# Routing tiles of a mixture of experts mapped in four phases instead of three

**Profile.** One profiled execution on the slowest core, in us unless ns is written; L12 is line 12 of the kernel. 1 busy time (PEld: TensorE's weight loads), 2 busy tenths in 40 slices (PEclk: granted clock), 3 DMA queues, 4 the chain that ended last, 5 costly groups with the idle time before them and its releaser, 6 DMA issues.

```text
span 788.8 us, 12280 instructions
## 1 busy us (share of the span) xinstructions
PE 658.5 (83%) x3092; PEld 489.9 (62%) x3092; DVE 616.0 (78%) x1776; ACT 538.9 (68%) x1531; POOL 508.0 (64%) x464
## 2 busy tenths in 40 slices
PE   2132787999999999999799999988776998979992
PEld 1020665877878778778578767775454665646661
DVE  2998988889999999999979967977589866453244
ACT  4454444677988788888468778766878776647772
POOL 3887799798796996977846334554124265676563
PEclk9999999999999999999989999999989999989996
DMA  7601575867667657587278676316012131223276
GB/s 225 224 1 55 137 183 136 172 164 144 163 140 162 136 138 163 141 136 169 81 134 188 161 142 154 85 48 226 22 48 86 44 105 53 74 78 86 85 206 205
DMA packets 91781, 100.60 MB, mean 128 GB/s; under 512 B 8497, under 2 KB 67153, under 8 KB 91585
## 3 DMA queue, kind: packets, MB, share of 16 engines
q1 hardware_dynamic: 85856, 86.71, 45.0%
q0 software_dynamic: 5856, 13.12, 5.2%
HBM read 66.36 MB, written 33.44 MB: 127 GB/s over the span
## 4 chain that ended last, share of the span: by engine, by line
PE 39%; POOL 20%; DVE 20%; issue 10%; ACT 10%; DMA 1%; SPq 0%; POOLq 0%; DVEq 0%; ACTq 0%
POOL av_l L2061 10%; PE bank L668 5%; POOL zl_l L2067 5%; PE bank L669 5%; PE bank L675 5%; PE bank L595 4%; POOL planes L2120 3%; PE bank L909 3%; ACT terms L1865 3%; PE bank L727 2%; PE bank L728 2%; PE bank L729 2%; DVE sc_l L1052 2%; PE bank L929 2%; DVE osum_l L1093 1%
## 5 line engine op out<-in xcount | busy, mean ns | idle before, releaser
L2067 POOL TENSOR_TENSOR zl_l<-z_l,zh_l 128x512 fp32r<-128x512 f32 x128 | 165.0, 1292 | 102.7 <-ACT zh_l L1815 98.3
L1865 ACT ACTIVATE terms<-bank,w_out_l 128x128 f32<-128x128 f32 x512 | 164.3, 505 | 48.2 <-PE bank L729 46.5
L668 PE MATMUL bank<-zh_l,wqkvhi_l 128*128 128x512 f32 x384 | 157.8, 411 | 7.3 <-ACT zh_l L1815 5.8
L2061 POOL TENSOR_TENSOR av_l<-sc_l,kd_l 128x512 f32<-128x512 f32 x126 | 151.3, 1223 | 18.3 <-ACT sc_l L1757 11.0
L669 PE MATMUL bank<-zh_l,wqkvlo_l 128*128 128x512 f32 x384 | 155.1, 404 | 0.0
L675 PE MATMUL bank<-zl_l,wqkvhi_l 128*128 128x512 f32 x384 | 114.3, 406 | 10.2 <-POOL zl_l L2067 10.0
L2120 POOL DMA_INDIRECT planes<-res_l,dest_l x71 | 69.3, 976 | 65.0 <-ACT res_l L1982 33.1
L1815 ACT ACTIVATE zh_l<-z_l 128x512 fp32r<-128x512 f32 x128 | 85.2, 666 | 34.1 <-DVE z_l L1206 24.7
L1206 DVE TENSOR_TENSOR z_l<-bank,w_all_l 128x512 f32<-128x512 f32 x128 | 87.0, 681 | 7.2 <-POOL zl_l L2067 4.6
L668 PEld LDWEIGHTS bank<-zh_l,wqkvhi_l 128*128 128x128 f32 x384 | 74.4, 194 | 28.0 <-issue 10.7
L675 PEld LDWEIGHTS bank<-zl_l,wqkvhi_l 128*128 128x128 f32 x384 | 70.5, 190 | 33.1 <-POOL zl_l L2067 17.7
(11 more groups left out here) (302 smaller groups left out, 1420.7 us busy)
## 6 DMA issues: line engine op xcount, KB each, us to landing
w_all_l<-w_rows SPq DMA_DIRECT2D x128, 256.0 KB, 3.6
sorted<-zero_row SPq DMA_DIRECT2D x30, 585.0 KB, 7.9
xs_l<-sorted SPq DMA_DIRECT2D x71, 65.0 KB
pw_rows<-pw_row_l SPq DMA_DIRECT2D x32, 128.0 KB, 2.7
pw_l<-pw_rows SPq DMA_DIRECT2D x8, 512.0 KB
parts_l<-planes SPq DMA_DIRECT2D x8, 512.0 KB, 4.9
w_ff_l<-in_w_ff SPq DMA_DIRECT2D x8, 384.0 KB, 6.7
xT_l<-in_xT SPq DMA_DIRECT2D x8, 256.0 KB, 4.1
```

The source lines that it names most:

```text
L668: e.matmul(bank[i], wqkv[0][:, k, i, :], zh[n % RING], start=k == 0, stop=False)
L1865: e.activation(terms[four // 2][:, :, n % 8], ob[:, col(i)], ACT.Copy, bias=0.0, scale=w_out[b % 2][:, j, n:n + 1]).then_inc(*out_act.up(b ...
L2061: e.tensor_tensor(dst, p, v, ALU.mult).then_inc(*av_made.up(av_count(b, n)[0], "av"))
L2067: e.tensor_tensor(zl[n % RING], z[n % 3], zh[n % RING].bitcast(F32), ALU.subtract).then_inc(*z_split.up(n, "z"))
```

**Starting point.**

| what | value |
|---|---|
| median of three runs | 788.58 us (787.87 to 792.46) |
| profiled execution | 790.62 us, span 788.8 us |
| TensorE (PE) busy | 658.5 us, 83% |
| VectorE (DVE) busy | 616.0 us, 78% |
| ScalarE (ACT) busy | 538.9 us, 68% |
| GpSimd (POOL) busy | 508.0 us, 64% |
| indirect transfers to `sorted` (L2107) | 64, about 0.98 us each |
| indirect transfers to `planes` (L2120) | 71, 0.98 us each |
| gate and up product (L909) | 142 matmuls, 0.61 us each |

**Computes.**

```python
logits = xf @ router_w.T
routing = softmax(logits)
top_w, top_i = top_k(routing, 2)
top_w = top_w / sum(top_w)
g = einsum('nd,ehd->neh', xf, w_gate)
u = einsum('nd,ehd->neh', xf, w_up)
h = silu(g) * u
y = einsum('neh,edh->ned', h, w_down)
out = einsum('ned,ne->nd', y, combine)      # combine: top_w at top_i, else 0
x = x + out
```

**Modification.** The phases begin after blocks 2, 4, 6 and 7, for 17, 16, 16 and 22 tiles. The tiles' first slot stays 150. The third map now has two levels, as the last one had (full tiles of the early blocks first, then others), and the count of where the early six blocks end is made by itself after block 5. The rows of blocks 3 and 7, which were sorted two transfers per slot in four slots, are sorted one per slot in eight like the others. The loads of the first six blocks' results start two slots later.

```diff
@@ -33,12 +33,11 @@
     return -(-(2 * blocks * BLK - E1 * (P - 1)) // P)
 
 
-LAST_BLOCKS = (3, 5, 7)
+LAST_BLOCKS = (2, 4, 6, 7)
 MTILES = 2 * NBLK * BLK // P + E1 - 1
-UPTO = (0, full_tiles(4), full_tiles(6), MTILES)
-PHASE_TILES = [UPTO[k + 1] - UPTO[k] for k in range(3)]
-EARLY_BLOCKS = LAST_BLOCKS[1] + 1
-REST = 2 * EARLY_BLOCKS * BLK // P + E1 - 1 - UPTO[2]
+UPTO = (0, full_tiles(3), full_tiles(5), full_tiles(7), MTILES)
+PHASE_TILES = [UPTO[k + 1] - UPTO[k] for k in range(4)]
+EARLY_BLOCKS, REST = 6, E1
 SORTED_ROWS = E1 * EXPERT_ROWS + 14 * P
 PAD_ROWS = MTILES * P
 ROW = P + 2
...
@@ -156,8 +155,8 @@
 GATHER, CLEARS = (2, 3, 5, 6), 30
 
 TILES_AT = 150
-LOAD_A = TILES_AT + UPTO[2] + REST + 5
-ADD_A, ADD_B = LOAD_A + 4, TILES_AT + MTILES + 4
+LOAD_A = TILES_AT + UPTO[3] + REST + 5
+ADD_A, ADD_B = LOAD_A + 3, TILES_AT + MTILES + 4
 FIRST, END = XS, TILES_AT + MTILES + 8
 
 
...
@@ -451,12 +450,15 @@
     pick_dve = signal("pick_dve", *numbered("rl", ("top", 4), ("idx", 4), "diff", "pick", "chosen", "marks",
                                             "before", "places", "place", "filled", "pos"))
     weights_dve = signal("weights_dve", "w0", "w1")
-    maps = [signal("map_first", "counts", "tiles", "full", "fresh", "sum", "first", "offset",
-                   "steps", "reached", "segment", "jumped", "base", "tile", "row", "e", "left", "took", "reach"),
-            signal("map_second", "over", "ends", "end", "counts", "tiles", "full", "fresh", "sum", "first", "offset", "steps", "reached",
-                   "segment", "jumped", "base", "tile", "row", "e", "left", "took", "reach"),
-            signal("map_last", "counts", "tiles", "more", "end", "fresh", "sum", "first", "behind", "offset", "steps",
+    mapped = ["counts", "tiles", "full", "fresh", "sum", "first", "offset", "steps", "reached", "segment", "jumped",
+              "base", "tile", "row", "e", "left", "took", "reach"]
+    maps = [signal("map_first", *mapped), signal("map_second", *mapped),
+            signal("map_third", "counts", "tiles", "full", "least", "more", "fresh", "sum", "first", "behind", "offset",
+                   "steps", "reached", "segment", "level", "jumped", "base", "tile", "row", "e", "left", "took", "both",
+                   "reach"),
+            signal("map_last", "counts", "tiles", "more", "full", "fresh", "sum", "first", "behind", "offset", "steps",
                    "reached", "segment", "level", "jumped", "base", "tile", "row", "e")]
+    ends_dve = signal("ends_dve", "over", "ends", "end")
     xs_turned = signal("xs_turned", "t")
     xs_copied = signal("xs_copied", "t")
     gated = signal("gated", "t")
...
@@ -1464,7 +1466,9 @@
             if b > 0:
                 w.wait_ge(*s.at(b - 1, "filled"))
             if b - 1 in LAST_BLOCKS:
-                w.wait_ge(*(maps[LAST_BLOCKS.index(b - 1)].at(0, "counts")))
+                w.wait_ge(*maps[LAST_BLOCKS.index(b - 1)].at(0, "counts"))
+            if b == EARLY_BLOCKS:
+                w.wait_ge(*ends_dve.at(0, "over"))
             w.wait_ge(*y_pe.at(b, "rank"))
             e.tensor_tensor(before, ranks_of(b, 0, TILES).rearrange("p (t n) -> p t n", t=TILES),
                             across(filled, E1), ALU.add).then_inc(*s.up(b, "before"))
...
@@ -1494,34 +1498,49 @@
             yield True
             w.wait_ge(*s.at(0, done))
 
+        def early_ends():
+
+            w.wait_ge(loaded["p2"], 16)
+            w.wait_ge(*pick_dve.at(EARLY_BLOCKS - 1, "filled"))
+            w.wait_ge(*maps[1].at(0, "full"))
+            yield from count_tiles(ends_dve, before_first, "over", "ends")
+            e.tensor_tensor(early_end, n_tiles, first_tile, ALU.add).then_inc(*ends_dve.up(0, "end"))
+            yield True
+
         def map_tiles(phase):
 
             s, n, levels = maps[phase], PHASE_TILES[phase], 1 + phase // 2
             start, middle, end = (reach[:, k, 0:E1] for k in range(3))
             w.wait_ge(loaded["p2"], 16)
-            if phase == 2:
-                w.wait_ge(*out_dve.at(NBLK - 1, "whole3"))
             w.wait_ge(*pick_dve.at(LAST_BLOCKS[phase], "filled"))
             if phase > 0:
                 w.wait_ge(*maps[phase - 1].at(0, "reach"))
-            if phase == 1:
-                yield from count_tiles(s, before_first, "over", "ends")
-                e.tensor_tensor(end, n_tiles, first_tile, ALU.add).then_inc(*s.up(0, "end"))
-                yield True
-                w.wait_ge(*s.at(0, "end"))
             if phase < 2:
                 yield from count_tiles(s, first_row, "counts", "tiles")
                 e.tensor_tensor(middle, n_tiles, first_tile, ALU.add).then_inc(*s.up(0, "full"))
                 yield True
                 w.wait_ge(*s.at(0, "full"))
+            elif phase == 2:
+                w.wait_ge(*out_dve.at(NBLK - 1, "whole3"))
+                w.wait_ge(*ends_dve.at(0, "end"))
+                yield from count_tiles(s, first_row, "counts", "tiles")
+                e.tensor_tensor(end, n_tiles, first_tile, ALU.add).then_inc(*s.up(0, "full"))
+                yield True
+                w.wait_ge(*s.at(0, "full"))
+                e.tensor_tensor(middle, early_end, end, ALU.min).then_inc(*s.up(0, "least"))
+                yield True
+                w.wait_ge(*s.at(0, "least"))
+                e.tensor_tensor(middle, middle, start, ALU.max).then_inc(*s.up(0, "more"))
+                yield True
+                w.wait_ge(*s.at(0, "more"))
             else:
                 yield from count_tiles(s, before_first, "counts", "tiles")
-                e.tensor_tensor(middle, end, start, ALU.max).then_inc(*s.up(0, "more"))
+                e.tensor_tensor(middle, early_end, start, ALU.max).then_inc(*s.up(0, "more"))
                 yield True
                 w.wait_ge(*s.at(0, "more"))
-                e.tensor_tensor(end, n_tiles, first_tile, ALU.add).then_inc(*s.up(0, "end"))
+                e.tensor_tensor(end, n_tiles, first_tile, ALU.add).then_inc(*s.up(0, "full"))
                 yield True
-                w.wait_ge(*s.at(0, "end"))
+                w.wait_ge(*s.at(0, "full"))
             e.tensor_tensor(n_left[:, 0:levels, :], reach[:, 1:1 + levels, 0:E1], reach[:, 0:levels, 0:E1],
                             ALU.subtract).then_inc(*s.up(0, "fresh"))
             yield True
...
@@ -1534,14 +1553,14 @@
             e.tensor_reduce(starts[:, 0:levels, :], tile_sum[:, 0:levels], AX, ALU.add).then_inc(*s.up(0, "first"))
             yield True
             w.wait_ge(*s.at(0, "first"))
-            if phase == 2:
+            if levels == 2:
                 e.tensor_scalar(starts[:, 1, :], starts[:, 1, :], starts[:, 0, E1:E1 + 1], None, ALU.add).then_inc(
                     *s.up(0, "behind"))
                 yield True
                 w.wait_ge(*s.at(0, "behind"))
             k = E1 if phase < 2 else 2 * (E1 + 1)
             firsts, bases = (t.rearrange("p a b -> p (a b)")[:, 0:k] for t in (starts, reach[:, 0:2, :]))
-            ts, hit, ix = tile_iota[:, 0:n], reached[:, 0:n, :] if phase < 2 else reached_last, tile_ix[:, :, 0:n]
+            ts, hit, ix = tile_iota[:, 0:n], reached[:, 0:n, :] if phase < 2 else reached_last[:, 0:n, :], tile_ix[:, :, 0:n]
             e.tensor_tensor(jumps[:, 1:k + 1], bases, firsts, ALU.subtract).then_inc(*s.up(0, "offset"))
             yield True
             w.wait_ge(*s.at(0, "offset"))
...
@@ -1574,16 +1593,21 @@
             e.tensor_scalar(tile_expert[phase], ix[:, 0, :], -1.0, float(E1 - 1), ALU.add, ALU.min).then_inc(
                 *s.up(0, "e"))
             yield True
-            if phase < 2:
-                took = steps[:, 0:E1]
-                e.tensor_scalar(took, starts[:, 0, 0:E1], -1.0, float(n), ALU.mult, ALU.add).then_inc(*s.up(0, "left"))
+            if phase < 3:
+                took = tile_sum[:, 0, 0:levels, :]
+                e.tensor_scalar(took, starts[:, 0:levels, 0:E1], -1.0, float(n), ALU.mult, ALU.add).then_inc(
+                    *s.up(0, "left"))
                 yield True
                 w.wait_ge(*s.at(0, "left"))
-                e.scalar_tensor_tensor(out=took, in0=took, scalar=0.0, in1=n_left[:, 0, :], op0=ALU.max,
+                e.scalar_tensor_tensor(out=took, in0=took, scalar=0.0, in1=n_left[:, 0:levels, :], op0=ALU.max,
                                        op1=ALU.min).then_inc(*s.up(0, "took"))
                 yield True
                 w.wait_ge(*s.at(0, "took"))
-                e.tensor_tensor(start, start, took, ALU.add).then_inc(*s.up(0, "reach"))
+                if levels == 2:
+                    e.tensor_tensor(took[:, 0, :], took[:, 0, :], took[:, 1, :], ALU.add).then_inc(*s.up(0, "both"))
+                    yield True
+                    w.wait_ge(*s.at(0, "both"))
+                e.tensor_tensor(start, start, took[:, 0, :], ALU.add).then_inc(*s.up(0, "reach"))
                 yield True
 
         def tile_dest(t):
...
@@ -1665,6 +1689,8 @@
```

(16 more changed lines are left out.)

**Forecast.** The prediction took VectorE's tile maps, chains of small dependent operations ahead of the hidden products, to be on the path: 788.6 + 3.8 (added map) - 0.7 (shorter last map) = 791.7 us, range 788.5 to 795.5.

**After the run.** The kernel now needs 0.53% more time.

| | before | after |
|---|---|---|
| median of 20 runs | 789.84 us | 794.29 us |
| lowest to highest | 787.87 to 792.46 | 789.98 to 797.99 |
| ratio of the two | | 1.0053 (95%: 1.0035 to 1.0071) |
| span of the profiled execution | 788.8 us | 792.2 us |

A forecast was written before the change was run, and what follows sets the result against it.

The forecast's parts named there:

- Starting with three blocks brings nothing: Start of the expert tiles: beginning phases after three blocks instead of four gains nothing, as no tile waits for its rows.
- Spreading the last block's scatters over eight slots brings nothing: Last block's scatters: no gain, as GpSimd's results have a ring of 20 and TensorE is full while GpSimd catches up.
- The first two maps cost what they cost, eight slots earlier: First two tile maps on VectorE: they move eight slots earlier and cost about the same; no size given for a change.
- The added map: New two-level map of 16 tiles on VectorE: a chain of some 5.3 us, of which TensorE loses 3.8 us.
- The last map: Final tile map on VectorE: 30 to 22 tiles saves 0.17 us in each of four operations, 0.7 us in all.
- the likeliest case: Whole kernel: the predicted time of 791.7 us.
- the starting point: Whole kernel before the change: 788.6 us, the time to which the prediction's terms were added.
- The rival: Added map hides where VectorE is idle over half the time, leaving 787.9 us; no chance of its own given.

**Why the prediction was right, and where its terms were off.**

The kernel became about half a per cent slower (789.84 to 794.29 us, ratio 1.0053), and the main cause is the one map more. It is a chain of 23 dependent operations of 0.12 to 0.45 us that VectorE does in one slot, ahead of the hidden product that TensorE needs next. The hidden product began 3.6 us later than before; TensorE stood 4.41 us where it had stood 0.87, and then ran for 5 us at a granted clock of 0.59 on average. The tiles behind it fell 5.3 us back. With that map's steps done three per slot over eight slots, all else as in the change, the kernel took 790.66 us, 1.0007 of the kernel before (0.9994 to 1.0021). With a copy of the map added to the kernel before, and nothing else, it took 794.47 us, 1.0065 (1.0042 to 1.0087).

**Starting with three blocks brings nothing: right, as far as the profiles show.** The argument was that no tile waits for its rows, as the first load was issued 6.4 us before its tile was turned. After the change it is issued 7.1 us earlier; the first tile is 1.1 us earlier, and from the second on the tiles are 0.5 us later than before. The slot of each tile is fixed in every engine's program, and the change left the first one at 150.

**Spreading the last block's scatters over eight slots brings nothing: not contradicted, and not settled.** With the scatters of blocks 3 and 7 in pairs again the ratio to the kernel before was 1.0051 (1.0030 to 1.0072), with the change as it is 1.0053; but the median of those five runs, 792.92 us, lies 1.37 us below that of the change.

**The first two maps cost what they cost, eight slots earlier: about right for the second.** The tiles lost 3.0 us at the second map's new place and got 3.8 back where it had been. TensorE's gap at the new place is 2.59 us, and 1.44 us stay at the old one, where it had been 3.65. With the third map spread, the same move of the second map came out at a loss: 3.0 us lost, 2.2 given back (3.95 to 1.77 us late). What the first map costs, ahead of all tiles, was not separated.

**The added map: the mechanism was right, the term too small.** The prediction put it at a chain of 5.3 us, of which TensorE would lose 3.8, as it had stood that long behind other maps. The chain was 5.61 us. About 2 us of it ran between the steps of a norm's chain that stood in that slot already, and the gap grew by 3.54 us (4.41 - 0.87), close to what was said. But the tiles fell 5.3 us back. Most of the rest, 1.8 us (5.3 - 3.54), is TensorE working at the low clock after the gap: the pair of gate and up matmuls took 1.91 us where it takes 1.02, and the matmuls beside it were slower in like measure. The prediction priced gaps by the idle time alone and left this out, although the kernel before shows the same two slow pairs, 1.91 and 1.60 us, behind its last map.

**The last map: right direction, too small.** It went from 30 to 22 tiles, for which 0.7 us was taken, 0.17 in each of four wide operations; these went from 0.70 to 0.55 us, 0.6 in all. The gap shrank by 0.89 us (4.08 to 3.19), and the tiles won 2.3 us (5.38 to 3.11 us late). The other 1.4 us is the clock again: behind the last map the granted clock was 0.50 and 0.76 in two stretches of 4 us before, and 0.57 and 1.00 after. The shorter map need not be the reason for that: with the map's copy added to the kernel before, the tiles also won 1.6 us at the last map, which kept its 30 tiles there. How much of the 2.3 us is the map's length stays open.

**The sum.** The prediction added 3.8 - 0.7 = 3.1 us. In the two profiles it was 5.3 - 2.3 = 3.0, with 0.1 us ahead of the added map and 0.2 behind the last: 3.3 us. That this is so close to the sum is luck: one term was 1.5 us too small, and the term taken off it 1.6. The medians stand 4.45 us apart, and the interval of the ratio is 2.8 to 5.6 us (0.35% to 0.71% of 789.84). The time of 794.29 us lies inside the range, 2.6 us above the likeliest case; 1.3 us of that is the starting point, 788.58 us from three runs where twenty gave 789.84, and 1.35 the growth. The rival was a map that hides in VectorE's idle time and lets the kernel win 0.7 us. VectorE was indeed little used there (1.82 us of 5 before), but a chain in one piece held up the next hidden product all the same. Spread out, the map did hide.

The Trainium skill, "TensorE: Matmul & The Clock Gate", in its part on the clock gate, says that the gate has two states, 1.2 GHz when cold and 2.4 GHz when warm. The trace agrees: the granted clock of a stretch lies between 0.50 and 1.00 (0.59 and 0.73 are means over both), a pair of gate and up matmuls takes 1.02 us at the high clock and 1.91 at the low one, and 1.60 and 1.79 fit pairs in which it rose.

The Trainium skill, "VectorE: DVE Perf Modes", in its section on the TRN2 errata, says that an operation from SBUF pays a fixed latency per instruction, and gives (N + 151)/0.96 ns for a float32 tensor_tensor add. By it, as estimates, 288 elements take 457 ns and 540 take 720. This case's trace is close: 0.44 and 0.70 us, on one partition. For 8 elements the formula gives an estimate of 166 ns, where the trace has 0.12 to 0.15 us. So nearly all of a short map step is fixed cost, and fewer tiles in a phase shorten only the four wide operations.

**What to carry to other kernels.**

Where engines follow a fixed interleaved program, price a chain of small dependent operations by how much later it makes the next thing that another engine needs, not by its busy time or by the engine's idle share: VectorE's busy time grew by 1.3 us and the kernel by 4.45, and the next hidden product began 3.6 us late. Try such a chain in pieces of a few steps per slot, where its result is not needed at once: here that took the loss away. An earlier start of a stage's inputs is worth something only where the stage waits for them, or where its place in the program moves too. And when a chain opens a gap of several microseconds on TensorE, add what its matmuls lose at the low clock behind it: read it from the kernel's own matmuls after its longest gap.

**What the runs showed of the hardware that was not expected.**

Behind a long gap TensorE lost a third to six tenths as much again as the gap had grown: 1.8 us over the 3.54 us of added idle time in the changed kernel. With the map added to the kernel before, the tiles fell 6.5 us back for 4.08 us of added gap (4.95 - 0.87), and with the scatters in pairs 4.8 for 3.59 (4.46 - 0.87).

The same gap does not always do it. At the place where the second map used to be, the changed kernel and the one in which the third map is spread over eight slots both have a gap of 1.44 us in the same instructions. Timeline of TensorE in the kernel with the spread map, there and a little later:

```profile
657.10 0.50 PE L811 MATMUL bank<-onehot,tabs_hl_l 128*128 128x512 f32 x1 [1.44 <-DVE onehot L1396]
...
659.30 1.06 PE L931 MATMUL bank<-w_ff_l,hT_l 128*128 x4
```

Busy time by stretch in that kernel:

```profile
656.00:660.00 4.00, 2.63 (x10) 1.74 (x11) 3.55 (x14) 2.82 (x8) 3.14 (x3) 0.86 0.27 83
660.00:664.00 4.00, 4.00 (x15) 2.57 (x15) 3.05 (x18) 1.53 (x4) 1.92 (x2) 0.71 0.17 50
```

And in the changed kernel:

```profile
654.00:660.00 6.00, 4.30 (x27) 3.12 (x26) 5.39 (x28) 4.50 (x14) 4.22 (x4) 1.00 0.28 77
660.00:664.00 4.00, 3.92 (x19) 2.22 (x19) 3.47 (x18) 2.98 (x9) 2.26 (x3) 1.00 0.18 55
```

In the first the clock fell behind the gap (0.86, then 0.71, and the four down matmuls take 1.06 us where they else take 0.61), in the second it stayed at 1.00. The kernel with the scatters in pairs has a gap of 1.43 us there, and its clock stayed at 1.00 too. The instructions and the gap are the same, so something else than the gap's length decides; what it is, and how often each kernel meets it, these single profiles leave open. It may be a part of the reason that the times of the changed kernel spread over 8.0 us (789.98 to 797.99) and those of the kernel before over 4.6, but no run was made to show that.
